# Two graph layers on one core: the first two node blocks summed side by side by quarters, and the last gates interleaved

## The edit

The turned rows of blocks 0 and 1 are stored by the host quarter by quarter with the two blocks next to each other, and loaded so. The products of the two blocks alternate, quarter by quarter; the first loads (a quarter of block 0 and two pieces of x) stay as they were. The first half of block 2's transposes now stands ahead of quarter 3, the second half behind it. The copy of the score sums out of PSUM is split from the score weights, and GpSimd's low weights come after the scales of blocks 3 and 1. VectorE's and ScalarE's orders follow; the turned low part of block 0 stands ahead of block 1's sum, and the first projection behind the second half of block 2's product. At the end, the projections of the last four gates come one step earlier and the last gates' steps stand between the steps of other blocks' chains. Left out of the diff: names of semaphores, the definitions of views (both blocks' mask parts now lie in h_lo), and the bodies of helpers that only lost an argument.

```diff
--- before.py
+++ after.py
...
@@ -237,42 +248,41 @@
                              sl_dram[0:1, g * GN:(g + 1) * GN].partition_broadcast(P)).then_inc(slrow_in, 16)
 
 
-            def load_piece(i):
-                cs = slice(i * QT * P, (i + 1) * QT * P)
-                sp.dma_start(rows[:, 0, cs], adj_t01[0][:, cs]).then_inc(direct_in[i], 16)
-
-            load_piece(0)
-            sp.dma_start(x1[:, 0:QT // 2, :], x[:, 0:QT // 2, :]).then_inc(x0_in, 16)
-            sp.dma_start(x1[:, QT // 2:QT, :], x[:, QT // 2:QT, :]).then_inc(x_in[0], 16)
-            load_piece(1)
-            load_x(1)
-            sp.wait_ge(direct_in[0], 16)
-            load_part(1, 0)
-            sp.wait_ge(x_in[0], 16)
-            load_part(0, 1)
-            load_x(2)
+            load_turned(0, 0, QT * P, first_in)
+            for i in range(2):
+                load_x(i * QT // 2, (i + 1) * QT // 2, x_piece_in[i])
+            load_turned(0, QT * P, TQ, turned_in[0])
+            load_turned(1, 0, TQ, turned_in[1])
+            sp.wait_ge(first_in, 16)
+            load_x(QT, 2 * QT, x_in[1])
+            sp.wait_ge(x_piece_in[1], 16)
+            load_turned(2, 0, TQ, turned_in[2])
+            sp.wait_ge(turned_in[0], 16)
+            load_x(2 * QT, 3 * QT, x_in[2])
+            sp.wait_ge(turned_in[1], 16)
+            load_part(0)
             sp.wait_ge(x_in[1], 16)
+            load_part(1)
+            sp.wait_ge(turned_in[2], 16)
+            load_turned(3, 0, TQ, turned_in[3])
+            sp.wait_ge(x_in[2], 16)
+            load_x(3 * QT, NB, x_in[3])
+            sp.wait_ge(part_in[0], 16)
             sp.dma_start(wt[:, :, :], wt_sa).then_inc(wt_in, 16)
             sp.dma_start(a_col[:, :, :], a_cols).then_inc(a_in, 16)
-            load_part(2, 0)
-            sp.wait_ge(part_in[1][0], 16)
-            load_part(2, 1)
-            sp.wait_ge(part_in[0][1], 16)
-            load_x(3)
-            sp.wait_ge(x_in[2], 16)
-            load_part(1, 1)
-            sp.wait_ge(part_in[2][0], 16)
-            sp.dma_start(w_f[:, :, :], w_cat).then_inc(w_in, 16)
-            sp.wait_ge(part_in[2][1], 16)
+            sp.wait_ge(part_in[1], 16)
             for b in range(3, NB):
                 once(sp, rows_in, 16 * (b - 3))
                 if b < 5:
-                    sp.wait_ge(lo0_done[b - 3], NQ)
-                    sp.wait_ge(pos0_done[b - 3], NQ)
+
+                    for d in range(2):
+                        sp.wait_ge(lo0_done[d], 2 * (b - 2))
+                        sp.wait_ge(pos0_done[d], 2 * (b - 2))
                 else:
                     sp.wait_ge(inc_done, through(b - 3, 1))
                 sp.dma_start(rows[:, b % 3, :], adj_b[b]).then_inc(rows_in, 16)
                 if b == 3:
+                    sp.dma_start(w_f[:, :, :], w_cat).then_inc(w_in, 16)
                     sp.dma_start(b_bc[:, :], bias_row.partition_broadcast(P)).then_inc(b_in, 16)
 
...
@@ -363,11 +374,11 @@
                 x_to_lo(t)
             scale_of(2)
             scale_of_direct(0)
-            w_to_lo(0)
-            w_to_lo(1)
             rsqrt_of_var(0)
             scale_of(3)
             scale_of_direct(1)
+            w_to_lo(0)
+            w_to_lo(1)
...
+            def direct_hi(b, q):
+                act.wait_ge(first_in if b == 0 and q == 0 else turned_in[q], 16)
+                nc.scalar.copy(hi_0[b][:, quarter(q), :], turned_tiles(b, q)).then_inc(hi0_done[b], 1)
+
+            direct_hi(0, 0)
+            x_to_hi(0, 0)
+            x_to_hi(0, 1)
+            direct_hi(1, 0)
+            for q in range(1, 3):
+                for i in range(2):
+                    direct_hi(i, q)
+                for i in range(2):
+                    x_to_hi(q, i)
             half_count()
-            x_to_hi(3)
-            direct_hi(1, 2, 2)
+            for i in range(2):
+                direct_hi(i, 3)
+            for i in range(2):
+                x_to_hi(3, i)
+            split_hi(2, 0)
+            signs(3)
+            score_sums()
+            positives(3)
             score_weights()
-            split_hi(2, 0)
             split_hi(2, 1)
-            signs(3)
-            positives(3)
             signs(4)
             turned_x1_hi(0)
             for b in range(2, L):
@@ -477,9 +485,12 @@
                         signs(b + 2)
                 x1_to_hi(b - 2)
                 split_hi(b + 1, 0)
-                h_to_hi(b - 2)
+                if b > 2:
+                    h_to_hi(b - 2)
                 if b + 2 < NB:
                     positives(b + 2)
+                if b == 2:
+                    h_to_hi(0)
                 turned_x1_hi(b - 1)
 
             def cols_hi(m):
...
@@ -722,35 +729,41 @@
                 nc.vector.scalar_tensor_tensor(out=y[:, :], in0=y[:, :], scalar=rdeg[:, c], in1=x1[:, b, :],
                                                op0=ALU.mult, op1=ALU.add).then_inc(y_done, 1)
 
-            direct_pos(0, 0, 1)
-            direct_lo(0, 0, 1)
+            direct_pos(0, 0)
+            direct_lo(0, 0)
             x_to_lo(0, QT)
-            direct_pos(0, 1, 1)
-            direct_lo(0, 1, 1)
-            x_to_lo(QT, 2 * QT)
-            direct_pos(1, 0, 2)
-            direct_lo(1, 0, 2)
-            direct_pos(0, 2, 2)
-            direct_lo(0, 2, 2)
+            direct_pos(1, 0)
+            direct_lo(1, 0)
+            for q in range(1, 3):
+                for b in range(2):
+                    direct_pos(b, q)
+                for b in range(2):
+                    direct_lo(b, q)
+                if q == 1:
+                    x_to_lo(QT, 2 * QT)
             other_half_count()
+            for b in range(2):
+                direct_pos(b, 3)
             build_inc(2, 0)
+            for b in range(2):
+                direct_lo(b, 3)
             x_to_lo(3 * QT, NB)
             build_inc(2, 1)
             degree(2)
-            direct_pos(1, 2, 2)
-            direct_lo(1, 2, 2)
             direct_count(0)
+            split_lo(2, 0)
             direct_sum(0)
             degree_inverse(2)
-            split_lo(2, 0)
             layer_norm_stats(0)
             layer_norm_moments(0)
+            direct_count(1)
+            normed(0)
+            build_inc(3, 0)
             split_lo(2, 1)
-            normed(0)
-            direct_count(1)
-            build_inc(3, 0)
+            turned_x1_lo(0)
             direct_sum(1)
-            turned_x1_lo(0)
+            layer_norm_stats(1)
+            layer_norm_moments(1)
             for b in range(2, L):
                 if b > 2:
                     build_inc(b + 1, 0)
...
@@ -759,11 +772,16 @@
                 if b > 2:
                     residual(b - 1)
                 degree(b + 1)
-                layer_norm_stats(b - 1)
+                if b > 2:
+                    layer_norm_stats(b - 1)
                 degree_inverse(b + 1)
-                layer_norm_moments(b - 1)
+                if b > 2:
+                    layer_norm_moments(b - 1)
+                else:
+                    normed(1)
                 split_lo(b + 1, 0)
-                normed(b - 1)
+                if b > 2:
+                    normed(b - 1)
                 h_rest(b - 2)
                 turned_x1_lo(b - 1)
...
@@ -913,16 +931,28 @@
                     agg_to_lo(g)
                 if kp in (6, 7) and m < NP - 1:
                     gated_neighbours(2 * g + kp - 6)
-            n = len(batches)
-            for i in range(NG - 1, n):
-                combine(i)
-                if i > NG - 1:
-                    finish(i - 1)
-                sigmoid_sum(i)
-                moments(i)
-                if i == NG - 1:
-                    gated_neighbours(NB // 2 - 1)
-            finish(n - 1)
+
+            i, last = NG - 1, NB // 2 - 1
+            combine(i)
+            logits(last)
+            sigmoid_sum(i)
+            attention(last)
+            moments(i)
+            combine(i + 1)
+            neighbours(2 * last)
+            neighbours(2 * last + 1)
+            sigmoid_sum(i + 1)
+            moments(i + 1)
+            combine(i + 2)
+            finish(i)
+            finish(i + 1)
+            sigmoid_sum(i + 2)
+            moments(i + 2)
+            combine(i + 3)
+            finish(i + 2)
+            sigmoid_sum(i + 3)
+            moments(i + 3)
+            finish(i + 3)
 
         @block.tensor
         def _(pe):
...
@@ -968,27 +998,24 @@
             def direct_products(b, q):
 
 
-                for kind in ("hh", "ph", "lh", "pl", "hl"):
+                t0 = q * QT
+                first, second, four = slice(t0, t0 + QT // 2), slice(t0 + QT // 2, t0 + QT), slice(t0, t0 + QT)
+                for kind, tiles in [("hh", first), ("hh", second), ("ph", four), ("lh", four), ("pl", four), ("hl", four)]:
                     if kind == "hh":
                         pe.wait_ge(hi0_done[b], q + 1)
-                        if q == 0:
```

(130 more changed lines are left out.)

## The program it belongs to

```python
# layer 0
mask = adj > 0
head = mask / max(sqrt(sum(mask, -1)), 1e-12)
inc = adj + head
x = layernorm(x + (inc @ x) / sum(inc, -1))
# layer 1
type_sum = adj @ x
attn_a = sigmoid(concat([type_sum, x]) @ Wa.T + ba)
attn_b = sigmoid(concat([type_sum, x]) @ Wb.T + bb)
h = x @ W_sa
e = where(adj != 0, exp(-leaky_relu(s_left[:, None] + s_right[None, :], 0.01)), 0)   # s = h @ a_sa halves
x_a = (e / (sum(e, 1) + 1e-5)) @ h
x_b = adj @ (x @ W_gcnb) + b_gcnb
x = layernorm(x + sigmoid(attn_a * x_a + attn_b * x_b))
```

## The kernel as it stood

| | before |
|---|---|
| median of 3 runs, us | 350.8 |
| the profiled execution, us | 350.48 |
| its span in the trace, us | 348.7 |
| TensorE matmul busy | 337.7 us, 97% |
| VectorE busy | 274.5 us, 79% |
| ScalarE busy | 264.4 us, 76% |
| TensorE granted clock | 0.995 |
| chain that ended last, by engine | TensorE 69%, VectorE 10%, DMA 8%, ScalarE 7% |

### One profiled run, no edit

How to read it: one execution, slowest core, us unless ns; L and a number is a source line. 1 busy time by engine, 2 the same in 40 slices (tenths; PEclk the granted TensorE clock), 3 DMA queues, 4 the chain that set the end, 5 groups by cost and what they waited for, 6 DMA issues and landing times.

```text
span 348.7 us, 6502 instructions
## 1 busy us (share of the span) xinstructions
PE 337.7 (97%) x2460; PEld 320.3 (92%) x2460; DVE 274.5 (79%) x478; ACT 264.4 (76%) x364; POOL 58.7 (17%) x113
## 2 busy tenths in 40 slices
PE   8998999999999999999999999999999999999991
PEld 7898999999999999988989889999989899898991
DVE  3678988888888888776886778977579977688775
ACT  4768678888888883779998879988868997597630
POOL 1326232222322222220000002000003000020002
PEclk9999999999999999999999999999999999999997
DMA  7965333353375102312436761532303622111001
GB/s 231 373 241 227 121 122 123 121 160 125 127 121 180 78 1 105 139 60 84 158 20 194 75 137 62 180 123 75 107 0 113 190 90 93 63 61 60 2 9 51
DMA packets 13662, 40.14 MB, mean 115 GB/s; under 512 B 3392, under 2 KB 5568, under 8 KB 11968
## 3 DMA queue, kind: packets, MB, share of 16 engines
q1 hardware_dynamic: 13632, 39.74, 37.0%
HBM read 37.63 MB, written 2.11 MB: 114 GB/s over the span
## 4 chain that ended last, share of the span: by engine, by line
PE 69%; DVE 10%; DMA 8%; ACT 7%; issue 4%; POOL 1%; SPq 1%; POOLq 0%; ACTq 0%; DVEq 0%
PE e_acc L941 12%; PE e_acc L943 12%; PE e_acc L942 12%; PE agg L943 5%; PE agg L941 5%; PE agg L942 5%; PE agg L937 3%; PE e_acc L937 3%; DMA sl_scratch<-nodecols 3%; DVE e_lo L782 3%; PE g_out L941 2%; PE e_acc L992 2%; DMA sl_rows<-sl_scratch 2%; PE g_out L943 2%; PE g_out L942 2%
## 5 line engine op out<-in xcount | busy, mean ns | idle before, releaser
L943 PE MATMUL e_acc<-h_hi,e_lo 128*128 128x258 f32 x256 | 72.3, 282 | 0.0
L942 PE MATMUL e_acc<-h_lo,e_hi 128*128 128x258 f32 x256 | 72.2, 282 | 0.0
L941 PE MATMUL e_acc<-h_hi,e_hi 128*128 128x258 f32 x256 | 72.2, 282 | 0.0
L941 PE MATMUL e_acc<-x_hi,blk_hi 128*128 128x256 f32 x224 | 64.2, 286 | 0.0
L943 PE MATMUL e_acc<-x_hi,blk_lo 128*128 128x256 f32 x224 | 63.0, 281 | 0.0
L942 PE MATMUL e_acc<-x_lo,blk_hi 128*128 128x256 f32 x224 | 62.8, 280 | 0.0
L782 DVE TENSOR_TENSOR e_lo<-e,e_hi 128x1024 fp32r<-128x1024 f32 x32 | 39.2, 1224 | 19.8 <-ACT e_hi L523 19.6
L941 PE MATMUL agg<-ct_hi,x_hi 128*128 128x512 f32 x128 | 50.4, 393 | 0.0
L943 PE MATMUL agg<-ct_hi,x_lo 128*128 128x512 f32 x128 | 50.2, 392 | 0.0
L942 PE MATMUL agg<-ct_lo,x_hi 128*128 128x512 f32 x128 | 50.1, 391 | 0.0
L942 PEld LDWEIGHTS e_acc<-h_lo,e_hi 128*128 128x128 f32 x256 | 48.4, 189 | 1.1
(11 more groups left out here) (125 smaller groups left out, 655.0 us busy)
## 6 DMA issues: line engine op xcount, KB each, us to landing
c<-adj_t SPq DMA_DIRECT2D x32, 512.0 KB, 3.4
rows<-adj SPq DMA_DIRECT2D x13, 1024.0 KB, 4.8
x<-x SPq DMA_DIRECT2D x3, 512.0 KB, 6.2
rows<-adj_t SPq DMA_DIRECT2D x3, 512.0 KB, 5.6
out<-z SPq DMA_DIRECT2D x3, 512.0 KB, 3.3
rows<-adj SPq DMA_DIRECT2D x2, 512.0 KB, 5.7
sl_rows<-sl_scratch SPq DMA_DIRECT2D x4, 256.0 KB, 5.1
w_f<-w_cat SPq DMA_DIRECT2D x1, 520.0 KB, 6.6
```

The lines of the kernel that those rows point to most:

```text
L941: nc.tensor.matmul(dst, hi, mv_hi, start=start, stop=False)
L942: nc.tensor.matmul(dst, hi, mv_lo, start=False, stop=False)
L943: return nc.tensor.matmul(dst, lo, mv_hi, start=False, stop=stop)
```

## Timing with the edit

| | before | after |
|---|---|---|
| median of 20 runs each, us | 350.59 | 352.15 |
| the profiled execution, us | 350.48 | 351.79 |
| its span, us | 348.7 | 350.0 |
| TensorE matmul busy, us | 337.7 | 338.5 |
| VectorE / ScalarE busy, us | 274.5 / 264.4 | 274.5 / 265.2 |

What follows compares the result with a forecast made beforehand. TensorE, busy 97% of the span, was taken to bound the kernel, leaving only waits and tail; 0.8 + 1.3 - 0.8 + 0.4 = 1.7 us, so 350.8 becomes 349.1 us, 8 times in 10 between 348.2 and 350.3.

Steps and rivals of the forecast that it cites:

- The first wait: Second product's wait for the first 1,024-column copy of x: 0.8 us, to go because block 1's quarter 0 comes second.
- The projection's 1.3 us: Wait before the first projection for turned block 0's low part: 1.3 us, to go because the projection moves 2.9 us later.
- a new 0.8 us: TensorE's added wait for block 1, whose chain can't start until block 0 is turned: 0.8 us lost.
- 5.2 were reckoned: Block 1's chain after the turn of block 0: 4.4 us, plus about 0.8 for ScalarE's copy and hand-overs.
- the 1.1 us that were taken off for a subtraction of VectorE: In block 1's old chain (32.85 to 38.40 us), block 3's subtraction, which now follows the chain: 1.1 us less.
- The end (0.4 us): VectorE starts the last block 0.9 us after TensorE stops; last gates in the gaps win half, 0.4 us.
- the gates' projections, taken as neutral: At the end, gates' projections come one block earlier but wait for the same data: nothing won.
- The strongest way to the other side: Block 1's serial chain runs 3 us or more over, delaying block 3's transposes and products: about 351.6 us; slower: 0.08.

Runs made afterwards that it cites:

- The end alone: Kernel before with only the change's two end hunks (order of last gates on VectorE, places of their projections on TensorE): 350.71 us, ratio 0.9981.

## Review

### Why the prediction was wrong

**The main cause of the outcome was not in the sum: the change moves tiles in SBUF, and TensorE streams more slowly on the new addresses.** The prediction took TensorE's running time as fixed ("only its waits and its tail can be won") and read the diff as an order of work. But the diff also declares a 16-byte tile for the score sums in the middle of the list, and all tiles declared behind it start 32 bytes further on in SBUF, the memory that the engines read their operands from. An unused tile at that place in the kernel before, with not one instruction changed, made that kernel slower by a ratio of 1.0057 (1.0036 to 1.0078). With the copy put into a tile that existed already, so that nothing moves and all of the new order stays, the changed kernel took 351.13 us beside 351.60 us before (0.9991, 0.9968 to 1.0014), while the change as it is took 352.37 us on the same chip (1.0031, 1.0010 to 1.0051). That is 0.4%, 1.2 us by the medians, and without it the change is within the noise of no change. So the move explains why the kernel became slower; why the forecast gain of 1.7 us did not come even without the move, the steps below show.

**The first wait (0.8 us to be won): it moved.** The order of products did take the wait for the second quarter's x away, but the first product then waited for its own second piece of x. In the six traces with this start and its loads untouched that wait is 0.6 to 1.6 us; in the four with the old start the old wait is 0.5 to 1.5 us. What TensorE waits for are the first loads, and how long varies from trace to trace by more than the 0.8 us at stake: 1.6 and 0.6 us in two traces of the changed kernel itself. Holding the later loads back until the second piece of x had landed only put a wait of 1.1 us on the next quarter.

**The projection's 1.3 us against a new 0.8 us: the mechanism was right, the new wait mis-sized.** The old wait, before the first projection, did go; the new one, for block 1, is 1.7 us in all traces with the new order, so nothing is left of this step. The chain of waits of the changed kernel (start, duration, step) shows it:

```profile
32.87 0.38 ACT xt_hi L430
...
33.61 0.21 DVE deg L720
...
35.34 0.44 DVE stats L648
...
35.83 0.47 issue
36.30 0.19 DVE mv L653
...
36.64 1.10 POOL var_g L353
...
37.82 0.56 POOL rstd L356
...
38.41 0.42 DVE x L679
...
38.88 0.44 PE g_out L983 x2
```

From the copy of the turned block to the normalised block 1 it is 6.0 us (32.87 to 38.83), where 5.2 were reckoned. Two pieces were not reckoned: 0.47 us ahead of the moments in which the engine waits for nothing that the profile shows, and 1.10 us for GpSimd's first step of the reciprocal root, which takes 0.19 us in 13 of its 16 instances. It came out just as VectorE began to build the next half block (36.40 to 37.68). And the 1.1 us that were taken off for a subtraction of VectorE were not there to be saved. In the kernel before, GpSimd's two steps ran during it (36.88 to 38.07) and ended at 37.95, just before the block's normalisation began at 37.99, as GpSimd's timeline there shows:

```profile
37.12 0.19 POOL L343 TENSOR_SCALAR var_g<-mv 128x1 f32<-128x1 f32 x1 [2.80 <-DVE mv L642]
37.40 0.55 POOL L346 TENSOR_TENSOR rstd<-var_g,minus_half 128x1 f32<-128x1 f32 x1
```

What did leave that stretch of the chain were VectorE's build of a half block and the low part of the turned block 0, together 1.6 us (34.52 to 36.13), so the errors partly cancel. With block 1's sum moved ahead again the wait fell to 1.0 us, and 0.3 us of the old one returned.

**The end (0.4 us): right in its net, in two larger terms.** VectorE starts the last block 0.04 us after TensorE's end instead of 0.88, twice what was counted. But the gates' projections, taken as neutral, now stand one block earlier before data that comes no earlier, and put TensorE's end back by 0.38 us. The end alone gave a ratio of 0.9981 (0.9960 to 1.0001).

Put together, the terms as measured come to 0.1 us instead of 1.7: nothing for the first wait, 1.3 - 1.7 for the projection, 0.84 - 0.38 at the end. That fits the change with nothing moved, 0.5 us faster by the medians and within the noise.

The strongest way to the other side that the prediction named was a chain of block 1 that runs 3 us over (351.6 us). That chain ran 0.8 us over what was reckoned for it; the time came out slower, near that figure, but not by that way.

### What to carry to other kernels

A new tile in the middle of the declarations is a change of its own. Put it into a tile that is free at that time, as the run with nothing moved did (declaring it last would move nothing either, but was not tried), and look at the mean duration of untouched matmuls before explaining a small loss by the new order. Two landmarks on a stretch without waits, before and after, separate "TensorE waits" from "TensorE runs more slowly" to a hundredth of a microsecond, if both are TensorE's own: a landmark of VectorE was off by half a microsecond in one trace. And a small step of GpSimd on the critical chain must be priced beside what VectorE does at that moment, not alone.

### What the runs showed of the hardware

**TensorE's rate depends on where tiles lie in SBUF.** Both stretches read between TensorE's own landmarks (in layer 1 the 65th and the 192nd matmul of `h_hi` by `e_hi`), in us:

| move of the tiles | traces | layer 0 | layer 1 |
|---|---|---|---|
| none | 3 | 92.40 | 92.55 |
| 32 bytes, changed kernel | 5 | 92.84 to 93.14 | 93.30 |
| 32 bytes, kernel before | 1 | 92.84 | 93.48 |
| 128 bytes, changed kernel | 1 | 92.69 | 93.49 |
| 128 bytes, kernel before | 1 | 92.70 | 93.49 |

The granted clock over these stretches is 1.00 with and without the move. Why is left open: it is not the start at a multiple of 64 bytes alone, since the move by 128 keeps that. Nor need the slower matmul's own operands have moved: the projections to h read only tiles that kept their address, and the group of `w_lo` by the turned block takes 282 ns in the three traces without a move, 284 or 285 with 32 bytes and 286 with 128 (means of 32 matmuls whose ends are modelled). Whether the traffic of other engines meets TensorE's reads was not tried. The Trainium skill, "SBUF — State Buffer", section "Operand start alignment", asks only that an operand start at a multiple of its element size and says that this is about legality, not speed; all moves here kept to it, and cost up to 0.57%. The Trainium skill, "SBUF — State Buffer", section "SBUF: two separate sides", says that the port of TensorE never waits on anyone; by that the loss would not be a wait for another engine's traffic. No run here shows this, or its contrary.

**A step of GpSimd can stand still under one of VectorE.** Timelines of VectorE and GpSimd in the changed kernel:

```profile
36.40 1.28 DVE L632 SCALAR_TENSOR_TENSOR inc<-pos,scale,rows 128x1024 f32<-128x1024 int8 x1
...
36.64 1.10 POOL L353 TENSOR_SCALAR var_g<-mv 128x1 f32<-128x1 f32 x1 [0.80 <-DVE mv L653]
...
45.62 0.19 POOL L353 TENSOR_SCALAR var_g<-mv 128x1 f32<-128x1 f32 x1 [0.80 <-DVE mv L653]
```

One element a partition takes 1.10 us and ends at 37.74, just behind VectorE's operation (37.68). Of the 15 other instances 13 take 0.19 us. The last two take 1.00 us, each inside a subtraction of VectorE with both inputs in SBUF (timelines of VectorE and GpSimd, the first of the two):

```profile
144.40 1.19 DVE L790 TENSOR_TENSOR ct_lo<-c,ct_hi 128x1024 fp32r<-128x1024 f32 x1
...
144.64 1.00 POOL L353 TENSOR_SCALAR var_g<-mv 128x1 f32<-128x1 f32 x1 [0.92 <-DVE mv L653]
```

The kernel before has the same two, at 1.00 us, so this price could have been read before the change. Under a subtraction with one input in PSUM, the one from 36.88 us in the kernel before, the step took 0.19 us. The Trainium skill, "SBUF — State Buffer", section "SBUF: two separate sides", describes this as an exclusive lock on a port pair that VectorE, with two SBUF inputs, and GpSimd share, held for a whole instruction; the traces agree, 1.10 and 1.00 us against 0.19.
